# Another order of the fill and of the first two batches in an adaLN layer kernel

### Which function is being tuned?

```python
mod = (silu(c) @ wmod).reshape(16, 6, 1, -1)
sa, ca, ga, sb, cb, gb = (mod[:, k] for k in range(6))
ga, gb = (sign(g) * maximum(abs(g), 0.25) for g in (ga, gb))   # sign(0) = 1
h = layernorm(x) * (1 + ca) + sa
# attention of h
q, k, v = split(rms(h) @ w_qkv.T, 3);  q = rms(q);  w = exp(rms(k))
y = sigmoid(q) * (cumsum(w * v, axis=1) / (cumsum(w, axis=1) + 1e-6))
u, g = split(y @ w_swiglu.T, 2)
x = x + ga * (h + u * silu(g) @ w_out.T)
# feed-forward part of the second h
h = layernorm(x) * (1 + cb) + sb
x = x + gb * ((silu(h @ w_gate.T) * (h @ w_up.T)) @ w_down.T)
```

### Which lines change?

The 256 KB weight chunks of the hidden layers are laid out and loaded in the order of first use instead of in groups of two expansion chunks and one contraction chunk. GpSimd makes the low parts of all chunks but 0, 1 and 4. The matmuls for the gates move behind the Q of batch 0, those for the modulation rows (`all_rows`) behind the first S steps, and the loads and stores of SyncE around them move along. The running sums and the transposed y of batch 0 take the bank `acc_d` instead of one that waits for `base`. ScalarE squares q and k from PSUM and then copies them, where it copied first; this holds in the loop as well. The hand-written orders of batches 0 and 1 are new on every engine, up to the same state at the loop's start. The core of the diff:

```diff
 CH = 2 * D
-GROUP = 3 * CH
 QKV0 = 0
 MIX0 = QKV0 + KD * 3 * D
-FFN0 = MIX0 + STEPS * GROUP
-WCOLS = FFN0 + STEPS * GROUP
+IN_AT = (0, 2, 4, 7)
+OUT_AT = (6, 9, 10, 11)
+FFN0 = MIX0 + 3 * STEPS * CH
+WCOLS = FFN0 + 3 * STEPS * CH
...
-WARMUP = 24
...
+WARMUP = 8
+
+
+VECTOR_LO = (0, 1, 4)
...
-    return w0 + j // 2 * GROUP + j % 2 * CH + (h * KD + f) * P
+    return w0 + (IN_AT[j // 2] + j % 2) * CH + (h * KD + f) * P
 
 
 def out_col(w0, j, f):
-    return w0 + j // 2 * GROUP + 2 * CH + j % 2 * D + f * P
+    return w0 + OUT_AT[j // 2] * CH + j % 2 * D + f * P
...
-            return mps[0] if isinstance(b, int) and b == 0 else mps[1]
+            return acc_d if isinstance(b, int) and b == 0 else mps[1]
...
             ln1_scale(0)
+            split(2)
             ln1_scale(1)
             rms_scale(at(0))
-            split(5)
+            split(3)
+            qk_scale(0)
+            pool.wait_ge(cum_ps, 1)
+            split(5, 6)
             rms_scale(at(1))
-            qk_scale(0)
-            split(6)
+            split(7, 8)
             qk_scale(1)
-            split(7, 8, 9, 10)
-            pool.wait_ge(mod_ps, 2)
+            split(9, 10)
             low(s_step(0, 0), 0)
+            split(11)
+            low(s_step(0, 1), 1)
             split(12)
+            low(s_step(0, 2), 2)
+            split(13)
+            low(s_step(0, 3), 3)
+            split(14)
...
-            def qk_squares(B, t):
+            def qk_squares(B, t, bk):
...
-                se.wait_ge(qk_out, TPB * b + t + 1)
+                se.wait_ge(qk_ps, TPB * b + t + 1)
...
+                    se.activation(junk[:, s, :], up_ps[bk][:, s * D:(s + 1) * D], ACT.Square,
                                   accum_out=qk_sq[:, t, s:s + 1]).then_inc(sq_done, 1)
+
+            def qk_part(B, t, bk):
+                qk_squares(B, t, bk)
+                qk_out_part(B, t, bk)
...
-                split(*splits[0])
                 if more:
                     ln1_scale(b + 2)
                 if attn:
                     qk_scale(b + 1)
                 low(s_step(b, 1), 1)
-                split(*splits[1])
                 low(s_step(b, 2), 2)
                 low(s_step(b, 3), 3)
-                split(*splits[2])
                 low(g_step(b - 1, 0), 0)
                 if more:
                     rms_scale(nxt(B, 2))
                 low(g_step(b - 1, 1), 1)
-                split(*splits[3])
                 low(g_step(b - 1, 2), 2)
                 ln2_scale(b)
                 low(g_step(b - 1, 3), 3)
@@ -447,26 +454,51 @@
             pool.affine_select(out=h_sb[:, 0, P:2 * P], in_=h_sb[:, 0, P:2 * P], compare_op=ALU.is_ge, fill=0.0,
                                base=-1, pattern=[[1, P]], channel_multiplier=-1).then_inc(cst_made, 1)
             ln1_scale(0)
+            split(2)
             ln1_scale(1)
             rms_scale(at(0))
-            split(5)
+            split(3)
+            qk_scale(0)
+            pool.wait_ge(cum_ps, 1)
+            split(5, 6)
             rms_scale(at(1))
-            qk_scale(0)
-            split(6)
+            split(7, 8)
             qk_scale(1)
-            split(7, 8, 9, 10)
-            pool.wait_ge(mod_ps, 2)
+            split(9, 10)
             low(s_step(0, 0), 0)
+            split(11)
+            low(s_step(0, 1), 1)
             split(12)
+            low(s_step(0, 2), 2)
+            split(13)
+            low(s_step(0, 3), 3)
+            split(14)
             ln1_scale(2)
-            low(s_step(0, 1), 1)
-            split(14)
-            low(s_step(0, 2), 2)
+            split(15)
+            b = 1
+            low(s_step(b, 0), 0)
+            split(16, 17)
+            low(s_step(b, 1), 1)
+            ln2_scale(0)
+            split(18)
+            low(s_step(b, 2), 2)
             rms_scale(at(2))
-            split(16)
-            low(s_step(0, 3), 3)
-            ln2_scale(0)
-            step(at(1), splits=((18,), (20,), (22, 24), (26,)))
+            split(19)
+            ln1_scale(3)
+            split(20)
+            qk_scale(2)
+            split(21)
+            low(s_step(b, 3), 3)
+            split(22)
+            low(g_step(0, 0), 0)
+            split(23)
+            rms_scale(at(3))
+            low(g_step(0, 1), 1)
+            split(24, 25)
+            low(g_step(0, 2), 2)
+            split(26)
+            ln2_scale(1)
+            low(g_step(0, 3), 3)
             with pool.Fori(*LOOP) as i:
                 step((2 * i, i, 0))
                 step((2 * i + 1, i, 1))
@@ -525,7 +557,6 @@
                 se.activation(hi[:, :, :], by_feat(ps), ACT.Copy).then_inc(hThi_ready, 1)
 
             def qk_out_part(B, t, bk):
-                se.wait_ge(qk_ps, TPB * B[0] + t + 1)
                 se.activation(tok[:, B[2], t, 0:2 * D], up_ps[bk][:, :], ACT.Copy).then_inc(qk_out, 1)
 
             def v_out_part(B, t, bk):
@@ -535,21 +566,26 @@
                 se.activation(tok[:, B[2], t, 2 * D:3 * D], gt_ps[bk][:, 0:D], ACT.Copy,
                               scale=r1[:, B[2], t:t + 1]).then_inc(v_out, 1)
 
-            def qk_squares(B, t):
+            def qk_squares(B, t, bk):
                 b = B[0]
-                se.wait_ge(qk_out, TPB * b + t + 1)
+                se.wait_ge(qk_ps, TPB * b + t + 1)
                 for s in range(2):
                     if t == 0:
-                        se.wait_ge(hsq_ready, TPB * (b + 1) if later(b) else 2 * TPB)
+                        se.wait_ge(hsq_ready, TPB * (b + 1) if later(b) else TPB)
                         if later(b):
                             se.wait_ge(sq_done, 2 * TPB * b)
                     else:
                         se.wait_ge(sq_done, 2 * TPB * b + s + 1)
-                    se.activation(junk[:, s, :], tok[:, B[2], t, s * D:(s + 1) * D], ACT.Square,
+                    se.activation(junk[:, s, :], up_ps[bk][:, s * D:(s + 1) * D], ACT.Square,
                                   accum_out=qk_sq[:, t, s:s + 1]).then_inc(sq_done, 1)
+
+            def qk_part(B, t, bk):
+                qk_squares(B, t, bk)
+                qk_out_part(B, t, bk)
 
             def exp_part(B):
                 se.wait_ge(rqk_ready, B[0] + 1)
+                se.wait_ge(qk_out, TPB * (B[0] + 1))
                 for t in range(TPB):
                     w = tok[:, B[2], t, D:2 * D]
                     se.activation(w, w, ACT.Exp, scale=rqk[:, t, 1:2]).then_inc(w_ready, 1)
@@ -573,46 +609,35 @@
                 se.wait_ge(h2T_ps, b + 1)
                 se.activation(h2T_hi[:, :, :], by_feat(mps[0]), ACT.Copy).then_inc(h2Thi_ready, 1)
 
-            def step(B, attn=True, more=True, splits=((), (), (), (), ()), first=False):
+            def step(B, attn=True, more=True):
                 b = B[0]
                 N = nxt(B)
                 tanh_s(b, 0)
                 high(s_step(b, 0), 0)
-                split(*splits[0])
-                if attn:
-                    qk_out_part(N, 0, 1)
+                if attn:
+                    qk_part(N, 0, 1)
                     v_out_part(N, 0, 1)
-                if not first:
-                    h2T_hi_part(b - 1)
-                if attn:
-                    qk_squares(N, 0)
-                    qk_out_part(N, 1, 0)
+                h2T_hi_part(b - 1)
+                if attn:
+                    qk_part(N, 1, 0)
                     v_out_part(N, 1, 0)
-                    qk_squares(N, 1)
                 tanh_s(b, 1)
...
             hT_hi_part(at(0))
             h_squares(at(0))
-            split(3, 4)
-            qk_out_part(at(0), 0, 0)
+            split(3, 4, 5)
+            qk_part(at(0), 0, 0)
+            qk_part(at(0), 1, 1)
             hT_hi_part(at(1))
+            exp_part(at(0))
             h_squares(at(1))
-            qk_squares(at(0), 0)
-            qk_out_part(at(0), 1, 1)
-            qk_squares(at(0), 1)
-            split(5)
-            qk_out_part(at(1), 0, 0)
             split(6)
-            exp_part(at(0))
-            qk_out_part(at(1), 1, 1)
             ww_hi_part(at(0))
+            qk_part(at(1), 0, 0)
             tanh_q_part(at(0))
-            qk_squares(at(1), 0)
-            qk_squares(at(1), 1)
             split(7)
+            qk_part(at(1), 1, 1)
+            v_out_part(at(1), 0, 0)
+            v_out_part(at(1), 1, 1)
+            split(8, 9, 10)
+            yT_hi_part(at(0))
             exp_part(at(1))
-            split(8)
             tanh_q_part(at(1))
-            split(9)
...
             ln1_h(at(0), rows1)
-            split(1, 2)
+            split(1)
             hT_lo_part(at(0))
             ln1_stats(at(1))
+            rms_prep(at(0))
             ln1_h(at(1), rows2)
-            hT_lo_part(at(1))
...
-            rms_prep(at(0))
+            split(4)
+            qk_args(at(0))
             v_part(at(0), 0, 0)
             v_part(at(0), 1, 1)
-            qk_args(at(0))
-            rms_prep(at(1))
-            base_part(at(0))
-            v_part(at(1), 0, 0)
```

(196 more changed lines are left out.)

168 lines of the change are left out of this document (89 added, 79 removed).

### Where does the old version spend its time?

One profiled execution on the slowest core, in us unless ns is written; L12 is line 12 of the kernel. 1 busy time (PEld: TensorE's weight loads), 2 busy tenths in 40 slices (PEclk: granted clock), 3 DMA queues, 4 the chain that ended last, 5 costly groups with the idle time before them and its releaser, 6 DMA issues.

```text
span 698.3 us, 14566 instructions
## 1 busy us (share of the span) xinstructions
PE 670.4 (96%) x5349; PEld 650.0 (93%) x5349; DVE 503.7 (72%) x960; ACT 305.4 (44%) x669; POOL 250.9 (36%) x215
## 2 busy tenths in 40 slices
PE   8874989999999999999999999999999999999997
PEld 6564988999999999999999999999999999999996
DVE  5887778776868777777868777786877777575352
ACT  4733453535444353535444353544436353533231
POOL 1424354343333334333333334333333433233232
PEclk9999999999999999999999999999999999999999
DMA  8033311111100100110010111101011000000000
GB/s 329 19 95 105 98 55 31 47 31 47 31 30 15 45 30 30 45 30 30 15 50 25 30 45 30 45 21 39 15 38 37 15 30 15 16 16 16 17 16 15
DMA packets 15785, 29.52 MB, mean 42 GB/s; under 512 B 1904, under 2 KB 1904, under 8 KB 15760
## 3 DMA queue, kind: packets, MB, share of 16 engines
q1 hardware_dynamic: 15760, 29.19, 12.8%
HBM read 24.92 MB, written 4.26 MB: 42 GB/s over the span
## 4 chain that ended last, share of the span: by engine, by line
PE 83%; DVE 9%; issue 3%; ACT 3%; POOL 2%; POOLq 0%; DVEq 0%; ACTq 0%
PE bank L1065 15%; PE bank L1067 15%; PE bank L1066 15%; PE bank L1090 8%; PE bank L1092 8%; PE bank L1091 8%; PE bank L1140 3%; PE bank L1160 3%; PE bank L1162 3%; PE bank L1161 3%; DVE act L712 1%; DVE act L708 1%; DVE den L824 1%; PE bank L1184 1%; POOL a_lo L395 1%
## 5 line engine op out<-in xcount | busy, mean ns | idle before, releaser
L395 POOL TENSOR_TENSOR a_lo<-act,a_hi 128x512 fp32r<-128x512 f32 x128 | 173.7, 1357 | 332.1 <-ACT a_hi L501 332.1
L501 ACT ACTIVATE a_hi<-act 128x512 fp32r<-128x512 f32 x128 | 80.8, 632 | 180.3 <-DVE act L712 179.5
L1065 PE MATMUL bank<-yT_hi,w_hi 128*128 128x256 f32 x512 | 145.2, 284 | 6.2 <-DVE w_lo L276 5.2
L1090 PE MATMUL bank<-a_hi,w_hi 128*128 128x256 f32 x512 | 144.6, 282 | 6.2 <-POOL a_lo L395 6.2
L1065 PE MATMUL bank<-h2T_hi,w_hi 128*128 128x256 f32 x512 | 145.5, 284 | 0.0
L1066 PE MATMUL bank<-yT_lo,w_hi 128*128 128x256 f32 x512 | 144.8, 283 | 0.0
L1067 PE MATMUL bank<-yT_hi,w_lo 128*128 128x256 f32 x512 | 144.7, 283 | 0.0
L1092 PE MATMUL bank<-a_hi,w_lo 128*128 128x256 f32 x512 | 143.2, 280 | 0.0
L1091 PE MATMUL bank<-a_lo,w_hi 128*128 128x256 f32 x512 | 143.1, 279 | 0.0
L1066 PE MATMUL bank<-h2T_lo,w_hi 128*128 128x256 f32 x512 | 143.0, 279 | 0.0
L1067 PE MATMUL bank<-h2T_hi,w_lo 128*128 128x256 f32 x512 | 142.9, 279 | 0.0
(11 more groups left out here) (111 smaller groups left out, 1031.3 us busy)
## 6 DMA issues: line engine op xcount, KB each, us to landing
rows<-mod_rows SPq DMA_DIRECT2D x30, 256.0 KB, 3.2
stage<-weights SPq DMA_DIRECT2D x27, 256.0 KB, 5.4
x_sb<-x SPq DMA_DIRECT2D x16, 256.0 KB, 3.0
base<-xT SPq DMA_DIRECT2D x16, 256.0 KB, 2.7
outT<-x1T SPq DMA_DIRECT2D x16, 256.0 KB, 2.1
act<-wmod SPq DMA_DIRECT2D x2, 512.0 KB, 5.3
x1T<-wmod SPq DMA_DIRECT2D x1, 512.0 KB, 3.5
mod_rows<-h_sb SPq DMA_DIRECT2D x1, 32.0 KB, 1.6
```

The source lines that it names most:

```text
L395: pool.tensor_tensor(a_lo[:, s, :], act[:, s % NACT, :], a_hi[:, s, :].bitcast(F32), ALU.subtract).then_inc(alo_ready, 1)
L501: se.activation(a_hi[:, s, :], act[:, s % NACT, :], ACT.Copy).then_inc(ahi_ready, 1)
L1065: pe.matmul(out, w_hi[:, c:c + P], hi, start=k == 0, stop=False)
L1090: pe.matmul(out, w_hi[:, c:c + P], hi, start=first, stop=False, skip_group_check=True)
```

### What were the times without the change?

| what | before |
|---|---|
| time, median of 3 runs | 702.27 us (702.23 to 702.97) |
| the profiled execution, its time; its span | 700.11 us; 698.3 us |
| TensorE, VectorE, ScalarE, GpSimd busy | 96%, 72%, 44%, 36% |
| TensorE busy in 0-10, 10-20, ... 100-110 us | 8.64, 8.30, 8.46, 7.30, 8.40, 4.80, 5.69, 10.00, 7.96, 9.58, 8.49 us |
| granted clock in the same stretches | 1.00, 0.83, 0.83, 1.00, 1.00, 0.86, 0.97, 0.83, 1.00, 0.83, 1.00 |
| VectorE busy in the same stretches | 4.74, 6.41, 7.96, 9.20, 8.20, 9.83, 5.52, 6.09, 8.21, 8.05, 8.05 us |
| low part of a weight chunk on GpSimd (14), on VectorE (13) | 1336 ns, 799 ns |
| square of q or k on ScalarE, with the read of its sum | 406 + 189 ns |
| the PSUM copy of q and k, of v on ScalarE | 592 ns, 470 ns |

### What was expected?

TensorE was taken as the bound from about 110 us on, so gains lay ahead of it: 2.5 us in the fill plus 8 in batches 0 and 1 minus 0.5 in the loop, 692.3 us, with 685 to 699 holding 8 times in 10.

### Did it help?

The kernel now needs 1.7% less time.

The changed kernel took 692.19 us (median of 4 runs, 690.39 to 693.27) against 702.62 us (median of 4, 702.23 to 703.95): a ratio of 0.983, interval 0.9806 to 0.9853, faster by 10.4 us.

The account below looks back on a forecast made before the run.

Parts of the forecast that it names:

- The fill gives 1 to 4 us, likely 2.5: Up to the first expansion step at 39.73 us: shorter VectorE chain, Y behind 20 fillers (some 4.9 us); gain 2.5 us.
- The 5.2 us go: Batches 0 and 1: TensorE's 5.2 us wait for chunk 13's low part goes, through GpSimd and chunks by first use.
- Batches 0 and 1 give 8 us net: From the first expansion step to the loop: shorter waits, less slow clock and VectorE work, minus new costs; about 8 us.
- The row products: Two row products on TensorE, moved from the fill into the stream of useful work of batches 0 and 1; cost 3.8 us.
- The wait for y of batch 1: In batches 0 and 1: Y of batch 1 was to wait some 2.5 us, a cost.
- The slow clock costs some 4 us there: Batches 0 and 1: the slow clock that follows TensorE's gaps cost some 4 us more, counted towards the gain.
- The count of slow stretches: Ahead of the loop, in the first 110 us: TensorE runs part of four stretches at 1.2 GHz.
- GpSimd gets 13 us more in a crowded stretch: Batches 0 and 1: GpSimd takes on 13 us more work, counted against the gain.
- The price of a low part on GpSimd: Ahead of the loop: two low parts on GpSimd take 2 x 1.34 us; ten low parts off VectorE save it 8 us.
- The loop loses 0.5 us to the later copies: In the loop: squares ahead of copies delay a PSUM bank's release by 1.2 us; cost 0 to 0.2 us per batch.
- Slower, 705 us: In the loop: uncovered bank release makes S wait 0.9 us in 14 passes, 12.6 us; chance of ending slower 0.11.

### Why the forecast total held, and which of its terms did not

The kernel became 10.4 us faster, 702.62 to 692.19 us; 692.3 us had been forecast, from 2.5 us in the fill, 8 us in batches 0 and 1, and a loss of 0.5 us in the loop. The total held by luck, because errors of opposite sign met. Against the second profile of the kernel before, whose time (703.74 us) lies among its ordinary ones, the gain is 4.6 us up to the first expansion step of batch 0 (40.22 to 35.59 us), 6.1 us from there to the loop (80.16 to 74.09 us), and nothing behind (581.62 and 581.72 us). Other pairs divide it otherwise. That step began at 39.73 to 41.48 us in five profiles with the old fill and at 34.70 to 35.59 us in three with the new one and its 20 fillers. The stretch from it to the loop took 77.0 to 80.2 us in three profiles with the old orders and 74.1 to 74.7 us in those three. So the fill gave 4 to 7 us of the gain, and batches 0 and 1 gave 2 to 6 us.

**The main cause** is the new hand-written orders ahead of the loop: less of the work that TensorE needs stands in an engine's queue behind work that is not needed yet. The first y is ready 7.2 us earlier, and in batches 0 and 1 TensorE is idle 9.6 us instead of 14.9. It has two parts.

- *The fill.* The first y (the attention output of batch 0, which the first expansion step reads) is ready at 30.1 us instead of 37.3. The traces show the steps: ScalarE squares q and k of both tiles before other work, and the seven gate operations of 1.4 us are off VectorE's chain, so the arguments of the factors that normalize q and k, begun at 21.75 us, begin at 17.36 us; from there to the start of the low parts for the running sums VectorE takes 4.2 us instead of 6.4, with less other work between; and the first running sums start at 22.38 instead of 29.27 us. That the fill's lead is worth its full size at the end is shown by changing nothing but the filler matmuls: with 8 of them the first expansion step began 2.6 us earlier and the kernel took 687.9 us, with 36 it began 2.2 us later and the kernel took 694.97 us, and the stretch up to the loop stayed at 74 us each time. With the gates put back alone, that step began 1.0 us later and the kernel took 694.11 us. The share of the squares was read from the traces and not tried alone. The separate bank for the sums won nothing that the traces show: in the kernel before, `base` was done at 24.2 us, and the sums started at 29.27 us, behind their low parts (28.85 us) and a row product.
- *Batches 0 and 1.* With about half of the fill's lead taken away by 36 fillers (first expansion step at 37.78 us), the kernel still took only 694.97 us, 7.8 us less than the kernel before beside it; 2 to 4 us of that are the lead that was left, the rest is made behind that step. TensorE's idle time there fell from 14.9 to 9.6 us. The new stretch also holds 3.8 us of row products that stood in the fill before, so its length shows less than the idle time does. The two large waits of before were 5.2 us for the low part of chunk 13 and 4.3 us for a_lo, the low part of the gated activations of the fourth expansion step of batch 0. Both came from the position of work in the queues of VectorE, ScalarE and GpSimd. For chunk 13, ScalarE, VectorE and TensorE in the kernel before:

```profile
50.28 1.14 ACT L490 ACTIVATE w_hi<-stage 128x512 fp32r<-128x512 f32 x2
```

```profile
50.83 1.74 DVE L824 RECIPROCAL den<-den 128x256 f32<-128x256 f32 x1
...
53.19 1.88 DVE L748 SCALAR_TENSOR_TENSOR h_sb<-h_sb,rstd,rows 128x256 f32<-128x256 f32 x2
...
56.38 0.68 DVE L276 TENSOR_TENSOR w_lo<-stage,w_hi 128x512 fp32r<-128x512 f32 x1
```

```profile
57.32 0.55 PE L1065 MATMUL bank<-yT_hi,w_hi 128*128 128x256 f32 x1 [5.20 <-DVE w_lo L276]
```

  The high part was made by 51.4 us, but VectorE came to the low part only at 56.38 us, behind work for the sums of batch 1 and the normalization of batch 2. a_lo stood on GpSimd behind the low part of chunk 16, whose high part on ScalarE stood behind two copies that wait for TensorE. Issuing the loads earlier alone left both waits as they were and the time at 703.39 us (ratio 0.9995). Giving the low parts to GpSimd in the old kernel, with a_lo ahead of the low part of chunk 16, cut them to 3.8 and 1.5 us, the stretch to 74.5 us, and the time to 698.98 us (ratio 0.9928, 0.9901 to 0.9956). How much of that is the engine and how much the place of a_lo no run tells; in the changed kernel the engine is not needed, as it took 693.28 us with eight low parts back on VectorE. No run changed the orders of batches 0 and 1 alone, so their share is what the other runs leave over.

Point by point:

- *The fill gives 1 to 4 us, likely 2.5, because 20 fillers stand ahead of the transposes of y.* The mechanism was right, the size too small: 4.1 us to the first profile, 4.6 to the second, up to 7 over all pairs. The lead of the first y, 7.2 us, was larger than I had counted. In the profiled execution of the changed kernel the fillers handed back 3.2 us of it and took 6.41 us instead of 4.9, part of them at 1.2 GHz; in three other kernels with the same 20 they took 4.8 us, as forecast.
- *The 5.2 us go because GpSimd makes the low part and the chunks come by first use.* The wait went, but neither reason is needed for it by itself. With the chunks in their old groups the changed kernel took 693.25 us, with eight low parts back on VectorE 693.28 us, and both reached the loop as early as the changed kernel. Time alone can't tell either from the changed kernel (its runs reach 693.27 us). From the first expansion step to the loop they took 74.65 and 74.60 us against 74.09 us, so each may be worth half a microsecond. The two were not put back together.
- *Batches 0 and 1 give 8 us net.* This is the term that was sized too large: 6.1 us against the second profile of before, and 2.9 us against the first, in which the clock was the luckier one (0.93 against 0.87). The row products cost what was forecast, 2 x 1.89 us, each a group of four matmuls between expansion steps. The wait for y of batch 1 was 0.9 us and not 2.5. What was missed are three new waits: 2.7 us ahead of the transposes for the second normalization of batch 0 (N(0)), 2.5 us for y of batch 2, and 3.1 us ahead of the transposes of batch 1's attention result (X(1)), together 8.3 us.
- *The slow clock costs some 4 us there, and these come back.* The loss depends on the execution: at 1.2 GHz were 10.8 us of this stretch in one profile of the kernel before, 20.8 us in another, and 10.4 us in the changed kernel. Against the first, which the forecast rested on, the clock gave almost nothing back; against the second 10.4 us less at 1.2 GHz are worth some 5 us, an estimate for a TensorE that is busy all that time. The count of slow stretches was wrong too: the table of before has six of eleven below 1.00, not four.
- *GpSimd gets 13 us more in a crowded stretch.* It was 7.2 us more from the first expansion step to the loop and 4.3 us more before. What it cost showed as one queue: the small operation for the second normalization of batch 0 waited behind two low parts and an a_lo, and VectorE behind it. GpSimd, then VectorE, in the changed kernel:

```profile
66.25 2.56 POOL L278 TENSOR_TENSOR w_lo<-stage,w_hi 128x512 fp32r<-128x512 f32 x2
68.75 1.31 POOL L406 TENSOR_TENSOR a_lo<-act,a_hi 128x512 fp32r<-128x512 f32 x1
70.01 0.71 POOL L400 TENSOR_TENSOR rstd<-var,neg_half 128x2 f32<-128x2 f32 x1
```

```profile
70.75 2.92 DVE L933 SCALAR_TENSOR_TENSOR h_sb<-h_sb,rstd,rows 128x256 f32<-128x256 f32 x2 [0.28 <-POOL rstd L400]
...
73.95 0.86 DVE L833 SCALAR_TENSOR_TENSOR base<-bank,gates,base 128x256 f32<-128x256 f32 x2
```

  The variance, which the small operation reads, was there at 66.3 us; the operation began at 70.01 us. N(0) started at 74.96 us, right behind the last of VectorE's lines. This chain is read from the trace; no run put the small operation first.
- *The price of a low part on GpSimd.* In the kernel before a chunk took 1.29 us there (median) and 0.69 us on VectorE, 1.9 times as long; so the ten chunks cost VectorE nearer 7 us than the 8 that were counted from the mean. The Trainium skill, "GPSIMD Engine Reference", section 4.1, puts two-input elementwise work on GpSimd at about twice VectorE's time; this case's trace agrees.
- *The loop loses 0.5 us to the later copies.* It lost nothing: 40.07 us per batch in both kernels, no wait in it. My count of the slack was too small.
- *Slower, 705 us, if the later release of the banks is not covered.* It was covered: TensorE is busy 300.00 of 300.00 us between 300 and 600 us.

### What carries over to other kernels?

In a fill where every engine works strictly in order, look for an engine that sits idle in front of something nobody needs yet, with something needed behind it; moving loads, or work to another engine, helps only if it breaks that order. A lead won ahead of a stretch is kept if the waits in the stretch are set by work that starts with the lead, and one run with a few more or fewer filler matmuls tells whether that is so. Fillers can cost more than the clock they keep: with 12 fewer of them the granted clock from the first expansion step to the loop stayed at 0.93, and the kernel took 687.9 us instead of 692.19, of which the profiles show 2.8 us. Before reading a difference of a per cent from two profiles, compare each profile's own time with the timed runs.

### What was not expected of the hardware?

The kernel before, unchanged, differs from execution to execution by more than most changes to it: 701.2 to 709.0 us over the timed runs beside the experiments. Two profiles of it have the same waits to within 0.3 us and the same loop, but a granted clock of 0.93 and 0.87 between the first expansion step and the loop, and that stretch is 3.2 us longer in the second. The Trainium skill, "TensorE: Matmul & The Clock Gate", "What's actually happening", says that the number of slow matmuls at the start of one and the same kernel varies from run to run; the traces agree, and here it varies some 40 to 120 us into the kernel as well. The changed kernel's runs spread less (690.39 to 693.27 us, granted clock 0.989 to 0.992 over the span, where the kernel before has 0.976 to 0.988), and so do those with 36 fillers (694.67 to 695.29 us). That fewer idle gaps of TensorE make for this steadier time fits these numbers, but was not tried by itself.
